# Last expert layer in three time chunks of 16, 12 and 4 steps in place of four of 8

### What does this kernel compute?

```python
# fourth layer, conditioning: a recurrence, one step after the other
def step(h, z_t):
    gate = jax.nn.sigmoid(h @ Wh.T + z_t @ Wz.T + b)
    h_new = jnp.tanh(h * leak + gate * z_t)
    return (h_new, h_new)
_, hs = jax.lax.scan(step, h_t, jnp.swapaxes(z, 0, 1))

# fourth layer, experts (E = 8, K = 2, d = 128, hidden 256)
logits = x @ Wg.T
top_v, top_i = jax.lax.top_k(logits, K)
gates = jax.nn.softmax(top_v, axis=-1)
...
pos = jnp.cumsum(onehot, axis=0) - 1          # place among all rows of this expert
keep = pos_f < cap
exp_batches = jnp.zeros((E, cap, d), x.dtype).at[flat_e, pos_safe].set(x[tok], mode='drop')
h = jnp.einsum('ecd,edf->ecf', exp_batches, W1)
inp, gate = jnp.split(h, 2, axis=-1)
h = jax.nn.gelu(inp, approximate=False) * gate
exp_out = jnp.einsum('eci,eid->ecd', h, W2)
gathered = exp_out[flat_e, jnp.minimum(pos_safe, cap - 1)]
contrib = jnp.where(keep, gates_f, 0.0)[:, None] * gathered
out = jax.ops.segment_sum(contrib, tok, num_segments=N)
```

### What does the change do?

The chunks of the last layer become 16, 12 and 4 steps. With that the routing of a chunk moves: in blocks 6 and 9 of `layer2` and for the last one in the tile loop, where before it stood in blocks 4, 6 and 8 and in the tile loop. Gathered results go to a ring of four quads, each of which waits for the combining of the quad four before it, where before a chunk of two quads was gathered once the chunk before it was combined. The order of combining in the tile loop follows from the tile counts (five quads in the loop, before six). ScalarE makes the high halves of two experts per block in place of one, and GpSimd makes all low halves ahead of the first scatter.

```diff
-STEPS3 = [8, 8, 8, 8]
+STEPS3 = [16, 12, 4]
+STEP03 = [0, 16, 28]
...
-QUAD3_AT = {CHUNK_TILE3[c + 1] + 12 + 8 * j: 2 * c + j for c in range(CHUNKS3 - 1) for j in range(2)}
+CHUNK3_OF = [c for c in range(CHUNKS3) for _ in range(STEPS3[c] // BS)]
+QUAD3_AT = {CHUNK_TILE3[c + 1] + 12 + 8 * j: STEP03[c] // BS + j for c in range(CHUNKS3 - 1) for j in range(STEPS3[c] // BS)}
+QUAD3_AT = {n: q for n, q in QUAD3_AT.items() if n < NTT3 + 3}
+ROUTE_AT = {(STEP03[c] + STEPS3[c]) // BS + 2: c for c in range(CHUNKS3 - 1)}
...
-        yg3 = hsrow[:, 0:16, :].rearrange("p (k s) d -> p k s d", k=2)
+        yg3 = [hsrow[:, 8 * q:8 * q + 8, :].rearrange("p (k s) d -> p k s d", k=2) for q in range(4)]
...
             def logits(b):
...
-                if b % 2 == 0:
-                    need(pe, idx3_done, b // 2)
+                if b * BS in STEP03:
+                    need(pe, idx3_done, STEP03.index(b * BS))
...
-                if tail and i >= 4 and i % 2 == 0:
-                    counted3(i // 2 - 2)
+                if i in ROUTE_AT:
+                    counted3(ROUTE_AT[i])
...
             def high_weights3(e):
-                if 0 <= e < E:
-                    act.wait_ge(l1w_in, 48)
-                    nc.scalar.copy(up3_hi[:, e, :], up3_raw[:, e, :]).then_inc(w1_hi_done, 1)
-                if e == 4:
+                for expert in range(2 * e, 2 * e + 2):
+                    if 0 <= expert < E:
+                        act.wait_ge(l1w_in, 48)
+                        nc.scalar.copy(up3_hi[:, expert, :], up3_raw[:, expert, :]).then_inc(w1_hi_done, 1)
+                if e == 3:
...
-                if tail and i >= 4 and i % 2 == 0:
-                    pick_steps(i // 2 - 2)
+                if i in ROUTE_AT:
+                    pick_steps(ROUTE_AT[i])
...
-                if tail and i >= 4 and i % 2 == 0:
-                    give_slots(i // 2 - 2)
+                if i in ROUTE_AT:
+                    give_slots(ROUTE_AT[i])
...
-            for j in range(BS):
-                recur(NB - 1, j)
+            layer2(NB + 1, main=False, middle=False, ahead=False)
...
             def gather3(q):
-                c, r = q // 2, (len(PARTS) + q) % RING
-                if q % 2 == 0:
+                c, r = CHUNK3_OF[q], (len(PARTS) + q) % RING
+                if q * BS == STEP03[c]:
                     for t in range(4):
                         pool.wait_ge(y_out[t], 16 * len(range(t, NTT + CHUNK_TILE3[c + 1], 4)))
-                    need(pool, orow_done, q)
+                if q >= 4:
+                    pool.wait_ge(orow_done, q - 3)
...
-            for e in range(4):
+            for e in range(E):
                 pool.wait_ge(w1_hi_done, e + 1)
                 nc.gpsimd.tensor_tensor(up3_lo[:, e, :], up3_raw[:, e, :], up3_hi[:, e, :].bitcast(F32),
                                         ALU.subtract).then_inc(w1_lo_done, 1)
+            pool.wait_ge(w2_hi_done, 1)
+            nc.gpsimd.tensor_tensor(down3_at[:, :, :, 1, :], down3_raw[:, :, :, 1, :],
+                                    down3_at[:, :, :, 0, :].bitcast(F32), ALU.subtract).then_inc(w2_lo_done, 1)
             pool.wait_ge(rows_zeroed[2], 16 * len(ZERO3_PIECES))
-            scatter3(0)
...
-            scatter3(2)
-            scatter3(3)
             for c in range(CHUNKS3):
-                pool.wait_ge(scattered3[c], 32 * (8 + (STEPS_OF[c] if c < CHUNKS else 0)))
+                scatter3(c)
+            for c in range(CHUNKS3):
+                pool.wait_ge(scattered3[c], 32 * (STEPS3[c] + (STEPS_OF[c] if c < CHUNKS else 0)))
```

More of the change, by code:

```diff
@@ L78 @@
 GROUP3_AT = {n - 2: g for g, n in enumerate(FIRST3)}
-QUAD3_AT = {CHUNK_TILE3[c + 1] + 12 + 8 * j: 2 * c + j for c in range(CHUNKS3 - 1) for j in range(2)}
+CHUNK3_OF = [c for c in range(CHUNKS3) for _ in range(STEPS3[c] // BS)]
+QUAD3_AT = {CHUNK_TILE3[c + 1] + 12 + 8 * j: STEP03[c] // BS + j for c in range(CHUNKS3 - 1) for j in range(STEPS3[c] // BS)}
+QUAD3_AT = {n: q for n, q in QUAD3_AT.items() if n < NTT3 + 3}
+ROUTE_AT = {(STEP03[c] + STEPS3[c]) // BS + 2: c for c in range(CHUNKS3 - 1)}
+MOST3 = max(STEPS3)
 WCOL3 = 1536
@@ L87 @@
 EARLY = 524
-CONSTS = [("ident", 128), ("before", 128), ("ones", 128), ("of8", 96), ("of12", 96), ("tile_no", 32)]
+CONSTS = [("ident", 128), ("before", 128), ("ones", 128), ("of8", 128), ("of16", 128), ("of12", 96), ("of4", 32), ("tile_no", 40)]
 ROW = P + 4
@@ L239, in mixer_kernel @@
             ("ysb3", [P, 4, P], F32), ("rows3_pad", [P, 1792], F32), ("orow", [P, 2, BS, P], F32)])
-        yg3 = hsrow[:, 0:16, :].rearrange("p (k s) d -> p k s d", k=2)
+        yg3 = [hsrow[:, 8 * q:8 * q + 8, :].rearrange("p (k s) d -> p k s d", k=2) for q in range(4)]
         small3 = sig_s[:, 1, :]
         pick3 = small3[:, 0:512].rearrange("p (k s e) -> p k s e", k=2, s=S)
[L243 to L247, removed]
+        place3 = [small3[:, 512 + E * at:512 + E * (at + n)].rearrange("p (e s) -> p e s", e=E) for at, n in zip(STEP03, STEPS3)]
+        slot3, sel3 = small3[:, 768:896], small3[:, 896:1024]
+        cnt3 = small3[:, 1024:1024 + 9 * E].rearrange("p (k e) -> p k e", e=E)
+        pos3 = small3[:, 1096:1160].rearrange("p (k s) -> p k s", k=2)
+        tiles3, tile3_f = small3[0:1, 1160:1480], small3[0:1, 1480:1520]
         wall3_e = wall3[:].rearrange("p (e w) -> p e w", e=E)
@@ L253, in mixer_kernel @@
         xrows3 = [nc.dram_tensor(f"xrows3{c}", (NT3[c] * P, P), F32).ap() for c in range(CHUNKS3)]
-        yrows3 = yrows + [nc.dram_tensor("yrows3", (NT3[3] * P, P), F32).ap()]
+        yrows3 = [nc.dram_tensor(f"yrows3{c}", (NT3[c] * P, P), F32).ap() for c in range(CHUNKS3)]
         (params_in, late_in, consts_in, wdown_in, l1w_in, w2_in) = map(
@@ L273, in mixer_kernel @@
         y_out = [sem(f"y_out{r}") for r in range(4)]
-        scattered3 = scattered + [sem("scattered3")]
+        scattered3 = scattered + [sem(f"scattered3{c}") for c in range(CHUNKS, CHUNKS3)]
         hs_turned, hsrow_done, idx3_done, tids3_done, turned3, turned3_hi, turned3_lo = map(sem, [
@@ L426, in load_rows3 @@
                 r, first = (len(GROUPS) + g) % 3, first - TID03[c]
-                sp.wait_ge(scattered3[c], 32 * (8 + (STEPS_OF[c] if c < CHUNKS else 0)))
+                sp.wait_ge(scattered3[c], 32 * (STEPS3[c] + (STEPS_OF[c] if c < CHUNKS else 0)))
                 if g >= 3:
@@ L852, in _ @@
                 if n == 6:
-                    counted3(3)
+                    counted3(CHUNKS3 - 1)
                 if 2 <= n < NTT3 + 2:
@@ L1246, in choose @@
             def choose(n, part, first, second, top, runner, sel, place):
-                mask, count = flat(wsel[:])[:, 0:n * E], flat(wsel[:])[:, 96:96 + n * E]
+                mask, count = flat(wsel[:])[:, 0:n * E], flat(wsel[:])[:, 128:128 + n * E]
                 of8, of_n = cst("of8")[:, 0:n * E], cst(f"of{n}")[:, 0:n * E]
@@ L1270, in slots @@
                 link(dve, dve.tensor_tensor(slot_e.rearrange("p s e -> p e s"), place, wide(base, n), ALU.add))
-                scratch = [flat(wsel[:])[:, 96 * k:96 * k + n * E].rearrange("p (s e) -> p s e", e=E) for k in range(2)]
+                scratch = [flat(wsel[:])[:, 128 * k:128 * k + n * E].rearrange("p (s e) -> p s e", e=E) for k in range(2)]
                 for k in range(2):
@@ L1702, in pick_steps @@
             def pick_steps(c):
-                at = slice(8 * c, 8 * c + 8)
+                n, at = STEPS3[c], slice(STEP03[c], STEP03[c] + STEPS3[c])
                 part = scores[:, at]
-                dve.wait_ge(logit_mm, 2 * c + 2)
-                link(dve, dve.tensor_copy(flat(part), TP[:, 8 * c * E:(8 * c + 8) * E]))
+                dve.wait_ge(logit_mm, at.stop // BS)
+                link(dve, dve.tensor_copy(flat(part), TP[:, STEP03[c] * E:at.stop * E]))
                 link(dve, dve.tensor_reduce(rowst[:, 0, at], part, X, ALU.max))
-                choose(8, part, pick3[:, 0, at], pick3[:, 1, at], rowst[:, 0, at], rowst[:, 1, at], sel3, place3[:, c])
-                dve.tensor_copy(cnt3[:, c, :], place3[:, c, :, 7]).then_inc(counts_done, 1)
+                choose(n, part, pick3[:, 0, at], pick3[:, 1, at], rowst[:, 0, at], rowst[:, 1, at], sel3[:, 0:n * E], place3[c])
+                dve.tensor_copy(cnt3[:, c, :], place3[c][:, :, n - 1]).then_inc(counts_done, 1)
             def give_slots(c):
-                at = slice(8 * c, 8 * c + 8)
+                n, at = STEPS3[c], slice(STEP03[c], STEP03[c] + STEPS3[c])
                 total, earlier, through, base = (cnt3[:, k, :] for k in (4, 5, 6, 7))
@@ L1722, in give_slots @@
                 link(dve, dve.tensor_scalar(total, TP[:, 256 + E:256 + 2 * E], 1.0 / P, 0.5 - 0.5 / P, ALU.mult, ALU.add))
-                slots(8, NT3[c], cnt3[:, 8, :], through, base, total, slot3, pick3[:, :, at], place3[:, c], pos3[:, :, at],
+                slots(n, NT3[c], cnt3[:, 8, :], through, base, total, slot3, pick3[:, :, at], place3[c], pos3[:, :, at],
```

(45 more changed lines are left out.)

### Where does the old version spend its time?

How to read it: one execution, slowest core, us unless ns; L and a number is a source line. 1 busy time by engine, 2 the same in 40 slices (tenths; PEclk the granted TensorE clock), 3 DMA queues, 4 the chain that set the end, 5 groups by cost and what they waited for, 6 DMA issues and landing times.

```text
span 892.4 us, 12605 instructions
## 1 busy us (share of the span) xinstructions
PE 624.5 (70%) x3376; PEld 496.1 (56%) x3376; DVE 597.4 (67%) x1456; ACT 446.7 (50%) x976; POOL 298.6 (33%) x285
## 2 busy tenths in 40 slices
PE   6468999999999877769600005676556879899950
PEld 5458987788777644447400003555445657777740
DVE  6777776667676523557869696787863576777742
ACT  4644665456555412138583557756334446565630
POOL 0777651004500072000058100125755424250624
PEclk9998999999999999989855558977666789999985
DMA  9938432113311120000000004001101224343521
GB/s 337 318 118 302 142 97 58 34 44 93 85 36 28 25 73 21 0 1 0 0 0 0 1 0 141 1 12 36 62 30 44 74 66 116 102 122 93 140 70 57
DMA packets 69041, 66.48 MB, mean 74 GB/s; under 512 B 8434, under 2 KB 58610, under 8 KB 68980
## 3 DMA queue, kind: packets, MB, share of 16 engines
q1 hardware_dynamic: 60788, 48.79, 17.7%
q0 software_dynamic: 8192, 16.92, 6.6%
HBM read 31.69 MB, written 33.99 MB: 74 GB/s over the span
## 4 chain that ended last, share of the span: by engine, by line
PE 48%; DVE 25%; ACT 13%; issue 8%; DMA 3%; POOL 2%; SPq 0%; DVEq 0%; POOLq 0%; ACTq 0%
PE bank L565 3%; PE bank L585 3%; PE bank L553 3%; PE bank L499 3%; PE bank L544 3%; PE bank L836 3%; PE bank L546 2%; PE bank L545 2%; PE bank L500 2%; PE bank L501 2%; PE bank L621 2%; ACT gate_s L1036 2%; DVE gate_s L1595 2%; DMA xg<-xrows 2%; PE bank L578 2%
## 5 line engine op out<-in xcount | busy, mean ns | idle before, releaser
L1871 POOL DMA_INDIRECT hrow<-yrows,idx x64 | 61.0, 953 | 173.9 <-DMA yrows<-ysb 155.3
L1914 POOL DMA_INDIRECT hsrow<-yrows,idx x64 | 60.5, 945 | 100.4 <-DMA yrows<-ysb 82.1
L1859 POOL DMA_INDIRECT xrows<-hrow,idx x64 | 65.9, 1030 | 40.9 <-DVE idx L1278 21.7
L565 PE MATMUL bank<-wall,hT_hi 128*128 (+1 forms) x255 | 78.7, 343 | 0.4 <-DVE ysb L1402 0.4
L836 PE MATMUL bank<-wall,hT_hi 128*128 x184 | 67.4, 366 | 16.0 <-DVE hT_lo L1780 11.3
L1903 POOL DMA_INDIRECT xrows<-hsrow,idx x64 | 62.6, 979 | 43.0 <-DVE idx L1278 22.6
L651 PE MATMUL bank<-con,tiny 128*1 128x128 f32 x5 | 1.9, 372 | 94.9 <-DVE tiny L1524 94.9
L1391 DVE SCALAR_TENSOR_TENSOR h<-bank,xg,silu 128x352 f32<-128x352 f32 x85 | 49.5, 582 | 23.8 <-PE bank L546 12.2
L1775 DVE TENSOR_TENSOR h<-bank,gelu 128x256 f32<-128x256 f32 x92 | 38.9, 423 | 35.8 <-ACT gelu L1179 31.0
L544 PE MATMUL bank<-wall,xg_hi 128*128 x170 | 59.8, 352 | 4.3 <-DVE xg_lo L1377 4.3
L950 ACT ACTIVATE silu<-bank,xg 128x352 f32<-128x352 f32 x85 | 47.3, 557 | 25.2 <-PE bank L546 24.6
(11 more groups left out here) (314 smaller groups left out, 2040.5 us busy)
## 6 DMA issues: line engine op xcount, KB each, us to landing
yrows<-ysb SPq DMA_DIRECT2D x177, 64.0 KB
xrows<-zeros SPq DMA_DIRECT2D x9, 792.0 KB, 7.5
xg<-xrows SPq DMA_DIRECT2D x20, 256.0 KB
xg<-xrows SPq DMA_DIRECT2D x19, 264.0 KB
wall_raw<-in_w_up SPq DMA_DIRECT2D x8, 352.0 KB, 9.9
xrows<-zeros SPq DMA_DIRECT2D x4, 680.0 KB, 5.0
tok<-in_x SPq DMA_DIRECT2D x4, 512.0 KB, 8.1
wall_raw<-in_w SPq DMA_DIRECT2D x2, 1024.0 KB, 6.8
```

The costliest lines, as they stand in the source:

```text
L565: last = pe.matmul(y, hT_hi[0:rows, n % 2, at], weights(n, rows, DOWN0 + 2 * P * c, 2 * P), start=(c == 0), stop=(c == 2))
L1859: nc.gpsimd.indirect_dma_start(out=xrows[c], out_offset=bass.IndirectOffsetOnAxis(ap=idx[:, k, s:s + 1], axis=0), in_=hrow[:, s, :], in_of ...
L1871: nc.gpsimd.indirect_dma_start(out=yg[:, k, s - STEP0[c], :], out_offset=None, in_=yrows[c], in_offset=bass.IndirectOffsetOnAxis(ap=idx[:, ...
L1914: nc.gpsimd.indirect_dma_start(out=yg3[:, k, s - 8 * c, :], out_offset=None, in_=yrows3[c], in_offset=bass.IndirectOffsetOnAxis(ap=idx[:, ...
```

### How long did it take before?

| | before |
|---|---|
| median of 3 runs | 898.62 us |
| profiled execution: its own time | 894.31 us |
| span of the profile | 892.4 us |
| mean granted TensorE clock | 0.866 |
| PE / DVE / ACT / POOL busy, share of the span | 70% / 67% / 50% / 33% |
| granted clock, 677 to 728 us | 0.77 |
| granted clock, 728 to 861 us | 1.00 |
| chain that ended last: PE / DVE / ACT / issue / DMA / POOL | 48 / 25 / 13 / 8 / 3 / 2% |

### What did the forecast say?

The prediction saw the last expert layer as one long pipeline (184.2 us for 92 tiles) with an exposed end of gathers. Savings of 14 + 10 + 1 = 25 us took 898.6 to 873.5 us, between 864 and 883.

### What happened to the run time?

Faster: a run takes 2.6% less time than it did.

The new kernel takes 873.57 us (median of 4 runs, 871.78 to 877.07) against 898.3 us before (893.33 to 899.58): a ratio of 0.9739, 95% interval 0.9692 to 0.9787, 24.7 us less.

What follows compares the result with a forecast made beforehand.

Steps and rivals of the forecast that it cites:

- Fewer tiles: Last expert layer's tile pipeline: 85 tiles in place of 92, 7 x 2.00 = 14 us less.
- A shorter end: Behind the last tile: the last chunk has 8 gathers in place of 16, 8 x 1.25 = 10 us less.
- The price of one gather: Last chunk's gathers on GpSimd at the kernel's end: 1.25 us each.
- the overlap: Late tile loop: the chunk of 12's 24 gathers, 30 us, just fit beside the last 15 tiles, also 30 us.
- The start of the expert layer: First expert tile: 32 scatters from slots at about 630 us, start at about 676 us; 1 us gained instead of 2.
- the weight halves: Blocks of layer 2: weight halves move to earlier blocks, at no net price.
- The fewer routings within layer 2: Layer 2: two routings in place of three, worth about 5 us, some 3 us back for routing in the last block.
- 14 + 10 + 1: Whole kernel: fewer tiles, fewer end gathers and earlier start sum to 25 us, 898.6 to 873.5 us.

### Why was the prediction right, and which of its steps missed?

The main cause is the chunk sizes. With four chunks of 8 put back and every other edit kept, the kernel took 894.06 us, against 873.57 us for the whole change and about 898 us before: 20.5 of the 24.7 us. They work through two things.

- **Fewer tiles: right in kind, 14 us forecast, 15.3 us of the stretch in the traces, of which the tiles alone are worth some 8 to 12.5.** A chunk has seven tiles for the experts' partly filled tiles, so one chunk less means 85 tiles in place of 92. The prediction priced a tile at 2.00 us, the average from the first tile to the last. That average holds the start of the pipeline: by 728 us, 50.7 us after the first tile, at a granted clock of 0.77, only 15 tiles were done; from there on, at a granted clock of 1.00, 77 tiles took 133.5 us, 1.73 each. From the first rows turned to the last store, 184.2 us became 168.9. Part of that seems not to be tiles, as one quad less is combined between them. With chunks of 16, 8 and 8, which have the same 85 tiles but six quads combined between them, as before, the stretch took 173.5 us, 10.7 less than before, 1.5 for each of the seven tiles. Eight empty tiles added to the middle chunk cost 14.3 us by the medians, 1.79 each, and lengthened the stretch by 8.8 us in the traces, 1.1 each; seven are worth 8 to 12.5 us by that. So a tile was priced too high, and the term came out near its forecast because something else, most likely the combination, which had no term, went the same way; the combination was not tried alone.

- **A shorter end: this is the step that failed, 10 us forecast, 5.2 measured.** The prediction took 8 gathers of 1.25 us off the end, because the middle chunk's 24 gathers (30 us) would fit beside the last 15 tiles, "also 30 us". But those 15 tiles took 24.5 us, 1.6 each, and the gathers began 2.4 us into them, when the store before had landed: from 827.21 us to the last tile's store at 849.40 only 22.2 us were left. So 14 gathers were left behind the last tile, where before there were 16. The end from the last tile's store shrank from 30.9 to 25.7 us: 2.5 us for two gathers, 1.4 because the queue is already running and needn't wait for the last store to land first, and 1.2 us between the landing of the last gather and the end (6.7 us in place of 7.9), whose cause was not traced. With eight empty tiles in the last chunk, where GpSimd has the time to finish first, the end was 20.1 us long, and the kernel 6.8 us faster than with the same tiles in the middle chunk. With chunks of 12, 16 and 4, which put 40 gathers in the queue at the end in place of 32, it took 879.7 us although the tiles began and ended earlier. The price of one gather was right; the overlap was not.

- **The start of the expert layer: 1 us gained was forecast, none was.** The mechanism was right: 32 scatters, a landing and a row load hold the first tile. But the first chunk's slots came at 633.9 us, not at about 630, and landing and load took 2.2 and 3.5 us, so that the first rows were turned at 680.50 us (forecast 676, before 677.30). Part is that layer 2 itself began 1.9 us later in this execution. Another part is the weight halves, which the prediction had moved "at no net price": with one expert per block the first scatter came 1.8 us earlier and the kernel took 871.13 us, 2.4 less, with overlapping ranges. The fewer routings within layer 2, forecast at 2 us net, gave 1.2: the last copy of states came 131.8 us after the first `modulate` of layer 2 (544.89 to 676.73 us) in place of 133.0 (543.04 to 676.08), but the first tile no longer waits for it. The later start cost little in the end: by 728 us the last addition of 15 tiles had begun in both kernels.

- **A sum that landed better than its terms.** 14 + 10 + 1 made 25 us, and 24.7 were measured. In the profiled executions the terms are 15.3 us for the tile stretch and 5.2 for the end, less 3.2 for the later start: 17.3 us. The other 7.4 us are outside these two traces, as one execution ran 4.0 us under its median and the other 3.5 over. The granted clock goes with that. Of 20 more executions of the kernel before, run beside the kernels of the experiments, 16 with a mean granted clock of 0.849 to 0.854 took 895.4 to 899.6 us, and 4 with 0.860 to 0.866 took 891.7 to 892.8. The profiled one had 0.866. The kernel after had 0.856 in its profiled execution, at 877.07 us, and 0.862 to 0.863 in the other three, at 871.8 to 874.0. At like clock the two kernels are about 18 to 22 us apart. What sets the clock of an execution, and whether the change raises it, was not shown. About 3 us (0.3 to 4.4) came with the edits beside the chunk sizes (894.06 us against 897.52), which the prediction had at zero. So the total is in part luck: it is no proof of the terms here.

The gathers at the end are a queue on GpSimd, one every 1.25 us, of which 0.94 is the instruction and 0.30 the gap before the next. The Trainium skill, in "Perfetto Trace Analysis" under "DMA Instruction — SWDGE (GPSIMD)", says that the profiled window of such a DMA ends when its descriptors are written and not when the data has moved. The trace agrees: the last gather is reported as 0.94 us long, and the sums that need it start 2.47 us after it was issued (865.97 to 868.44 us).

### What carries over to other kernels?

When a pipeline's tail is a serial queue on another engine, ask when that queue becomes empty, not how many of its entries belong to the last chunk: its work must fit beside the tiles at the pace of that stretch, here 1.6 us a tile and not the 2.0 us average. The chunk before the last sets the tail as much as the last one does. Padding per chunk is worth its tiles at their marginal price and not at the average of the whole pipeline. Adding empty tiles measures that price, once what they do to the end is taken off and executions of like granted clock are compared.

### What did the runs show of the hardware?

An elementwise operation of GpSimd on SBUF can hold up a VectorE operation until it is done. The timeline of the kernel before, GpSimd's subtraction for the low halves and a VectorE operation on 8 columns that takes 0.17 us in the first chunk's routing (at 592.45 us):

```profile
627.67 4.49 POOL L1930 TENSOR_TENSOR wall<-wall_raw,wall 128x2048 fp32r<-128x2048 f32 x1
627.77 4.41 DVE L1266 TENSOR_TENSOR sig_s<-sig_s 128x8 f32<-128x8 f32 x1
632.21 0.17 DVE L1267 SCALAR_TENSOR_TENSOR sig_s<-sig_s 128x8 f32<-128x8 f32 x1
```

The timeline of the kernel after shows the same where the change moved that subtraction to, ahead of the first routing:

```profile
598.90 0.18 DVE L1706 RECIPROCAL lsc<-lsc 128x4 f32<-128x4 f32 x1
598.99 6.56 DVE L1669 SCALAR_TENSOR_TENSOR oq_lo<-sig_s,oq_hi 128x512 fp32r<-128x512 f32 x2
600.05 4.96 POOL L1931 TENSOR_TENSOR wall<-wall_raw,wall 128x2048 fp32r<-128x2048 f32 x1
```

Two VectorE operations that took 0.68 us each on average before took 6.56 us together. Not every operation is held: the reciprocal above took 0.18 us within the time of two shorter subtractions of GpSimd (597.56 to 600.08 us). The Trainium skill, in "SBUF — State Buffer" under "SBUF: two separate sides", says that the port pair which VectorE and GpSimd share is an exclusive lock and not a split of bandwidth; both traces agree, with 4.41 us in place of 0.17. Moving the work did not take the price away; it moved it from the second chunk's slots to the stretch that the first chunk's slots depend on. In the kernel with one expert per block the same subtraction held an operation of the first chunk's routing for 4.41 us (622.12 us), and its slots still came earlier than with two. The indirect DMAs of GpSimd had no such effect: VectorE's step of the recurrence took 0.29 us at 648.77 us in the kernel before, while a scatter ran (648.53 to 649.49 us).
